# Null key's products behind the first queries, x normed first, an early activation table load, and a wait per quartet

## What was changed

U's products move from the head of TensorE's program to behind the first context's transposes, and to another PSUM bank; their copy on ScalarE moves behind the queries' copies. The product with U moves from ahead of the first scores to behind their second quartet. ScalarE begins with an Exp on 16 columns whose result nothing reads. VectorE norms x before it places the null key. Scores of a group's first batch wait for one quartet of queries at a time.

```diff
 # ScalarE
+            act.wait_ge(blk_zero, 3)
+            act.activation(lrec[:, :], PNR[:, 0, 0:16], ACT.Exp)
             act.wait_ge(ld_vec, 16)
-            act.wait_ge(u_ready, 1)
-            act.copy(U[:, :], pC[:, 0:P]).then_inc(u_copied, 1)
...
             copy_qk(0, True, range(0, 2))
             copy_cT(0, 0, True)
             copy_qk(0, True, range(2, HG))
+            act.wait_ge(u_ready, 1)
+            act.copy(U[:, :], pP[0][:, 0:P]).then_inc(u_copied, 1)
             act.wait_ge(sn_ready, 1)
 # TensorE
+            def null_key():
+                pe.wait_ge(nk_placed, 1)
+                for c in range(KC):
+                    ins = pe.matmul(pP[0][:, 0:P], WqT[:, c, :], NKblk[:, c * P:(c + 1) * P], start=(c == 0),
+                                    stop=(c == KC - 1))
+                ins.then_inc(u_ready, 1)
+
             pe.wait_ge(ld_wq, 16)
-            pe.wait_ge(nk_placed, 1)
-            for c in range(KC):
-                ins = pe.matmul(pC[:, 0:P], WqT[:, c, :], NKblk[:, c * P:(c + 1) * P], start=(c == 0), stop=(c == KC - 1))
-            ins.then_inc(u_ready, 1)
-
             pe.wait_ge(ld_wk, 16)
...
+                for q in quartets:
                     if k == 0:
-                        pe.wait_ge(qk_copied, g * HG + HG)
-                for q in quartets:
+                        pe.wait_ge(qk_copied, g * HG + q + 1)
...
             qk(0, True)
+            ctx_T(0, 0, True)
+            null_key()
+            scores(0, 0, 0, range(0, 2), first=True)
             pe.wait_ge(u_copied, 1)
-            ctx_T(0, 0, True)
             pe.matmul(pA[:, :], U[:, :], xnT[:, :], start=True, stop=True).then_inc(sn_ready, 1)
-            scores(0, 0, 0, first=True)
+            scores(0, 0, 0, range(2, HG))
 # VectorE: the lines that place NKblk (and their waits on ld_vec and blk_zero)
 # move from ahead of the norm of x to behind it
```

More of the change, by code:

```diff
@@ L991, in place @@
                 ins.then_inc(done, 1)
-            dve.wait_ge(ld_vec, 16)
-            dve.wait_ge(blk_zero, 3)
-            place(NKblk, lambda e, kp: VEC[64 * e:64 * e + 64, V_NK:V_NK + 1].broadcast_to([64, 4]), nk_placed)
             dve.wait_ge(ld_x, 16)
@@ L1023, in first_norm @@
                     ins.then_inc(ctx_normed, 1)
+            dve.wait_ge(ld_vec, 16)
+            dve.wait_ge(blk_zero, 3)
+            place(NKblk, lambda e, kp: VEC[64 * e:64 * e + 64, V_NK:V_NK + 1].broadcast_to([64, 4]), nk_placed)
             dve.wait_ge(ld_first, 16)
```

## The computation

```python
x = x + xattn(layernorm(x), ctx_1024, mask, ln1_s, ln1_b, lnc_s, lnc_b, Wq, Wkv, null_kv, Wo, lno_s, lno_b)
x = x + local_attn(layernorm(x), ...)
x = x + ffn(layernorm(x), ...)

# in xattn
xn, cn = _ln(x, ln1_s, ln1_b), _ln(context, lnc_s, lnc_b)
q = xn @ Wq
k, v = split(cn @ Wkv, 2)                 # 16 heads of 64
k = concatenate((null_k, k)); v = concatenate((null_v, v))
sim = einsum('bhid,bhjd->bhij', q * 16 ** -0.5, k)
attn = softmax(where(mask, sim, -max))
out = einsum('bhij,bhjd->bhid', attn, v)
return _ln(out @ Wo, lno_s, lno_b)
```

## Where the time went without the edit

| what | value |
|---|---|
| runs | 294.9, 295.69, 295.86 us; median 295.69 |
| profiled execution | 295.1 us, span 293.3 us |
| TensorE (PE) busy | 259.1 us, 88% of the span |
| VectorE (DVE) busy | 206.8 us, 71% |
| ScalarE (ACT) busy | 183.9 us, 63% |
| table load of ScalarE, at U's copy | 10.88 to 12.16 us |
| A's products, second half | 1.06 us, from 11.98 us |
| x's transposes on TensorE | 0.66 us, from 12.97 us |
| xnT on the chain that ended last | 0.68 us, from 14.40 us |
| first context's transposes on that chain | 0.45 us, from 19.00 us |
| VectorE takes the first quartet's scores | from 22.61 us |

### One profiled run, no edit

The page is one execution under the profiler, slowest core; times in us unless marked ns, Lnnn a source line. Parts: engine busy times, 40 slices in busy tenths (PEclk is TensorE's granted clock), DMA queues, the critical chain, the costliest instruction groups (busy, mean ns, idle before and its releaser), DMA issues.

```text
span 293.3 us, 5462 instructions
## 1 busy us (share of the span) xinstructions
PE 259.1 (88%) x1570; PEld 170.8 (58%) x1570; DVE 206.8 (71%) x810; ACT 183.9 (63%) x421; POOL 54.1 (18%) x167
## 2 busy tenths in 40 slices
PE   0879489999999999989999997999798997999884
PEld 0764246757558576444856644585454746566784
DVE  1958778756668688786868778675844685778855
ACT  0554353867775777886576887657764386575673
POOL 2300702632011623210261321002000020000000
PEclk9999969999999999999999999999999999999998
DMA  7999300000005100000000000000000000000001
GB/s 199 337 385 376 115 0 1 4 0 0 0 2 179 37 3 1 1 2 0 0 0 0 0 0 0 0 2 1 0 3 0 0 2 1 0 2 0 2 1 36
DMA packets 11286, 12.42 MB, mean 42 GB/s; under 512 B 888, under 2 KB 7552, under 8 KB 11264
## 3 DMA queue, kind: packets, MB, share of 16 engines
q1 hardware_dynamic: 9184, 11.11, 11.4%
q10 hardware_dynamic: 2080, 1.05, 1.3%
HBM read 11.90 MB, written 0.26 MB: 41 GB/s over the span
## 4 chain that ended last, share of the span: by engine, by line
PE 68%; DVE 15%; ACT 8%; issue 5%; DMA 2%; POOL 1%; ACTq 0%; SPq 0%; DVEq 0%
PE pS L703 18%; PE pA L719 17%; PE pP L712 8%; PE pM L681 5%; PE pC L760 5%; PE pC L692 2%; DMA VEC<-vec_dram 2%; PE pA L912 1%; PE pC L649 1%; DVE SM L1053 1%; PE pM L789 1%; DVE SM L1254 1%; PE pP L899 1%; PE pS L890 1%; PE pS L899 1%
## 5 line engine op out<-in xcount | busy, mean ns | idle before, releaser
L703 PE MATMUL pS<-cnT,QK 128*128 128x512 f32 x128 | 62.4, 611 | 3.4 <-DVE mrow L1053 1.4
L1053 DVE CUSTOM_DVE_ANT_0 SM<-pS,MB 128x512 f32<-128x512 f32 x64 | 44.0, 691 | 28.1 <-PE pS L703 27.8
L719 PE MATMUL pA<-PT,NC 128*128 128x512 f32 x128 | 62.3, 598 | 0.0
L445 ACT ACTIVATE SM<-SM,negm 128x512 f32<-128x512 f32 x64 | 45.3, 712 | 0.0
L453 ACT COPY PT<-pP 128x512 f32<-128x512 f32 x64 | 36.0, 591 | 11.0 <-PE pP L712 10.8
L712 PEld LDWEIGHTS pP<-CON,SM 128*128 128x128 f32 x256 | 30.6, 141 | 20.3 <-issue 16.8
L712 PE MATMUL pP<-CON,SM 128*128 128x128 f32 x256 | 38.5, 274 | 1.6 <-ACT PT L453 1.6
L703 PEld LDWEIGHTS pS<-cnT,QK 128*128 128x128 f32 x128 | 23.1, 194 | 28.5 <-issue 18.7
L1072 DVE TENSOR_SCALAR SM<-SM,rinv 128x512 f32<-128x512 f32 x64 | 28.1, 502 | 0.6
L470 ACT ACTIVATE AC<-pA,VEC 128x512 f32<-128x512 f32 x16 | 12.4, 773 | 25.7 <-PE pA L719 25.7
L719 PEld LDWEIGHTS pA<-PT,NC 128*128 128x128 f32 x128 | 21.1, 190 | 11.8 <-issue 9.3
(11 more groups left out here) (200 smaller groups left out, 423.3 us busy)
## 6 DMA issues: line engine op xcount, KB each, us to landing
CTX<-ctx_in_dram SPq DMA_DIRECT2D x3, 1024.0 KB, 10.4
CTX<-ctx_in_dram SPq DMA_DIRECT2D x2, 512.0 KB, 7.9
MK<-mask_dram SPq DMA_DIRECT2D x4, 256.0 KB, 9.6
W1s<-w_dram SPq DMA_DIRECT2D x4, 256.0 KB, 7.2
CTX<-w_dram SPq DMA_DIRECT2D x4, 256.0 KB, 3.4
WqT<-wqT_dram ACTq DMA_DIRECT2D x1, 512.0 KB, 5.4
WkT<-wkT_dram ACTq DMA_DIRECT2D x1, 512.0 KB, 8.4
WvT<-wvT_dram SPq DMA_DIRECT2D x1, 512.0 KB, 9.7
```

The costliest lines, as they stand in the source:

```text
L445: act.activation(SM[:, k, q, :], SM[:, k, q, :], ACT.Exp, bias=negm[:, k, q:q + 1], scale=SCALE, accum_out=rsum[:, k, q:q + 1]).then_inc(e ...
L703: pe.matmul(pS[q % 2][:, :], QK[:, k, 4 * q:4 * q + 4, :].rearrange("p h i -> p (h i)"), cnT[:, k % 2, :], start=True, stop=True).then_inc ...
L719: ins = pe.matmul(pA[:, :], NC[:, k, t, :], PT[:, t, :], start=(t == 0), stop=(t == T - 1))
L1053: ins = dve.tensor_tensor_reduce(SM[:, k, q, :], pS[q % 2][:, :], MB[:, k % 2, :], 1.0, -BIG, ALU.add, ALU.max, mrow[:, k, q:q + 1])
```

## Expected

The opening chain, from loads through A's products, copies and first queries to first scores, was taken to bound the kernel. Queries 0.5 us later plus 1.0 us for the product with U gave 1.5 us slower: 297.1 us, range 294.9 to 298.9.

## Timing with the edit

Run time stayed within half a per cent, up by 0.5%.

The changed kernel takes 296.79 us (median of 20 runs, 295.11 to 298.52) against 295.73 us before (20 runs, 294.53 to 296.39). The ratio is 1.005, with a 95% interval of 1.0027 to 1.0072: about 1.1 us slower. The profiled execution took 297.67 us, so it is one of the slower ones, and its trace shows more loss than the median does.

The account below looks back on a forecast made before the run.

Parts of the forecast that it names:

- Slower, by a slow start of TensorE: Opening: A's products, now TensorE's first work, run at half pace, about 2.1 us a half; chance of slower 0.54.
- Queries 0.5 us later: Opening: A's halves end near 11.8 and 13.9, so the first queries start near 15.6 instead of 15.12.
- The queries' own pace: First queries: beginning at the slow pace was given only as the upper part of the range, to 298.9 us.
- The product with U costs 1.0 us between the quartets: First scores: the 1.02 us product now stands between second and third quartet, where TensorE has no break; 1.0 us more.
- The sum: Whole kernel: 0.5 us for later queries and 1.0 us for the product with U make 1.5 us slower.
- VectorE works without a gap, so a later first score moves all that follows: After the opening: VectorE has no gap, so a later first score delays everything behind it about one for one.
- The wait per quartet gains nothing: Ahead of the first score: no gain, since the null key's products, 1.9 us, fill that gap.
- norming x first only makes slack: Opening, VectorE: no gain, since x's transposes were done before A's copies.

## Looking back

### Why the prediction was right, and which of its terms were off

The main cause of the loss is TensorE's pace in the opening. The null key's products, taken out of the front, had kept the engine busy while it waited for WkT. In the three traces with that opening it came to full pace in or right behind A's first half, which took 1.43, 1.75 and 1.99 us: the second half takes 1.06 us and the queries 3.88 us in each. Now A's products are the engine's first work, and both their halves, and at times some of the queries, run at about half pace. That this is the lower of the clock's two levels, 1.2 GHz, is read from the passes, which take twice as long; the granted clock reads 1.00 there. The loads do not explain it: they move 389 GB/s at 17 us, where the queries are slow, and 391 GB/s at 19 us, where the same passes are at full pace. With eight products of no use put back in that place, and all else as changed, the kernel took 294.45 us, 2.34 us less than the changed kernel's 296.79. (The kernel before took 295.73 us, and 295.60 in the runs beside this one; that it is beaten is not clear of the noise.)

- **Slower, by a slow start of TensorE: right.** The forecast was 1.5 us slower, because A's products would run at half pace; measured were 1.1 us. The rows behind it were the null key's passes, 0.234 us each against 0.121 us for the same shape later. In the changed kernel A's first half takes 2.08 us, as forecast; behind the added products it takes 1.11 us.
- **Queries 0.5 us later: too much.** They start at 15.18 instead of 15.12, so this term is 0.06 us. A's products ended at 13.28, not at the forecast 13.9: they started at 9.48 and not at 9.66, and the second half begins at 11.32 while the first still runs to 11.56, so that it adds 1.72 us and not 2.1. Against the kernel before they end 0.24 us later, and 0.18 us of this comes back on ScalarE, which copies the first half while the second is computed; before, it was loading the table until 12.16.
- **The queries' own pace: left out of the sum.** The prediction had them take the same time as before, and gave a slow start of theirs only as the upper part of its range. In the profiled execution they took 5.36 us instead of 3.88, the largest loss of all. In another execution of the same opening, with products added only behind it, they took 3.89 us. This fits the spread of the changed kernel, 3.4 us (295.11 to 298.52) against 1.9 us before (294.53 to 296.39). Fourteen products of no use that kept TensorE busy ahead of the later slow stretch left three runs of the changed kernel with a mean granted clock of 1.00 over the whole kernel. They took 294.63, 296.08 and 296.27 us: 1.5 us and more apart, as the two paces of the queries are, with no later fall of the clock to explain it. Which of these runs had slow queries no trace shows.
- **The product with U costs 1.0 us between the quartets: much too large.** The prediction read four quartets in 3.99 us as work without a break. The eight passes are about 0.43 us each, 3.4 us in all; in the rest TensorE waited, for VectorE's mask of the first quartet and then of the second, because a third quartet's scores go to the bank of the first. The product fills most of that wait: on the chain the stretch from the first score to the end of the last mask grew from 4.72 to 5.02 us in the changed kernel and to 5.03 us (20.21 to 25.24) with the eight products added. The term is 0.3 us.
- **The sum was near the median partly by luck.** Its two terms, 0.5 and 1.0 us, came to 0.06 and 0.30 us. The term put at nothing, the queries' pace, made up for them: 1.48 us in the profiled execution and nothing in another. (The 1.5 us on 295.69 make 297.2; the forecast says 297.1.)
- **VectorE works without a gap, so a later first score moves all that follows: the effect right, the reason not.** VectorE is busy for 71% of the span before, and TensorE for 88%. The delay passes on all the same: 1.70 us at the end of the opening, 1.53 us at the third context's first scores.
- **The wait per quartet gains nothing, and norming x first makes only slack: close, by the trace.** The last copy of the queries ends at 22.75 us and the first score starts at 22.59, right behind the null key's products, so the wait per quartet is worth a few tenths at most. x's norm ends at 9.1 us, while x's transposes wait for their turn behind A's products until 13.2 us. Neither part was run alone.
- **The later slow stretch adds 1.0 us in the profiled execution, and is not the cause.** There the clock comes back at about 45.6 us instead of 42.0 us. With the fourteen products ahead of that stretch, the kernel before took 294.11 us and the changed one 295.24 us: still 1.13 us apart by their medians, though the intervals of the two overlap. In runs with a mean granted clock of 0.996 or more the two do not overlap: 293.76 to 294.17 us against 294.50 to 296.71 us.

Neither opening is steady. The changed one ended its last mask at 27.78 us in one execution and at 26.23 us in another; that of the kernel before at 26.08 us and at 26.74 us. The loss of 1.1 us is one between medians of 20 runs, not between any two executions.

The Trainium skill says in "TensorE: Matmul & The Clock Gate", section "What's actually happening", that the engine's default is the lower clock, that activity releases it, and that the point of release is not tied to the start of the kernel. The traces agree: whichever full 128x128 passes open the kernel take about 0.235 us each (3.75 and 3.78 us for 16), and the queries of one and the same opening take 5.36 or 3.89 us.

### What to carry to other kernels

Before moving work out of the front of TensorE's program, look at the time of one pass there and of the same shape later. Here the early ones took twice as long, and removing them handed the slow passes to what came next, which was on the path. A product in a gap between two waits can earn more than it costs, as the fourteen unread products did. Divide a group's time by its passes before calling it gapless. Where a kernel's times fall in groups, compare runs of the same mean granted clock, and do not read a single trace as the median.

### What the runs showed of the hardware that was not expected

- With the product with U moved out of the gap ahead of the first score, TensorE was idle there for 1.92 us. Shortly after it went back to work the granted clock fell to 0.50, and four passes took 3.09 instead of 1.72 us. In the kernel before, with 1.06 us of idle time at the same place, the clock did not fall. Of the six runs with the longer gap only three have a mean granted clock as low as the traced one (0.981; the others 0.987 and 0.994).
- The granted clock reads 1.00 from the start to the end of the queries in every trace, also where the passes take twice their later time (0.234 against 0.121 us each). There the durations of the passes tell the pace, and the column does not.
- Work that nothing reads can shorten a kernel: fourteen products of 3.39 us in all, put in an idle time of TensorE, took the kernel before from 295.60 to 294.11 us (a ratio of 0.9967, 0.9941 to 0.9992). The low clock from 35 to 42 us, which had begun in that idle time, was gone in the trace; the profiled execution had a fall at 210.7 us instead, and only two of the nine runs have a mean granted clock as low as that one (0.991).
